# A four-layer attention and MoE kernel on eight cores: the input row loaded ahead of the tables, ScalarE's first copies and the graph transpose reordered, and the causal layer's keys and values computed in three other places

## The chip, the cores and the metric

The kernel runs on the eight cores of one Trainium2 chip, one launch, with no traffic between the cores. Each core has a TensorE (PE; its weight loads are listed as PEld), a VectorE (DVE), a ScalarE (ACT), a GpSimd (POOL) and a SyncE (SP), which here issues every load from memory. The metric is the device time of the slowest of the eight cores, in microseconds.

## The reference

A batch of 4 sequences (256 rows of 256) goes through four layers. Each layer is an attention-like mixer whose output is gated by a tanh and added to x, then a feed-forward part, added in the same way. Cut to what matters here:

```python
# layer 0 mixer: a learned graph over the context (top 76 of 256 per row)
sim = einsum('bhnd,bhmd->bnm', ctx@Wq.T, ctx@Wk.T) / (sqrt(d)*H)
A = sigmoid(sim) * (sim >= top_k(sim, 76)[..., -1:])
A = (A + swapaxes(A, -1, -2)) * 0.5          # the transpose of A is needed
x = x + tanh(g) * ((1-gamma)*layernorm(x) + gamma*A)
# layer 0 ffn: 16 experts, 6 taken per row, plus shared ones: y = silu(x@W1)*(x@W3)@W2
# layer 1 mixer ("latent"): 16 heads, weights that can be folded from the weights alone:
q_big = einsum('bshk,hkq->bshq', (x@Wq.T), w_kc_q)   # W_qr, w_kc_kv, W_kr, Wo likewise
# layer 1 ffn ("ternary"): w -> clip(round(w / mean(abs(w))), -1, 1) for three matrices
# layer 2 mixer ("shared"): 16 heads over the context, output Wc; ffn ("lora"): W_base + top-2 LoRA
# layer 3 mixer ("causal"): keys, values = split(ctx @ Wkv_expand.T); masked softmax; Wout
# layer 3 ffn ("adapter"): top 2 of 8 experts, relu(x@Wd+bd)@Wu + bu, weighted
```

Two things matter below. The keys and values of the last mixer depend on the context alone, so they can be computed at any time after their weights are there. The thresholds of the ternary weights need the sum of the absolute values of each whole matrix.

## The kernel before, in words

**Tiling.** Each core holds one half (128 rows) of one sequence, one row per partition, as `X` inside the tile `first`. All eight cores run the same program on different data. Weights arrive by DMA in the order in which SyncE's block issues them: `start` (context and layer 0's projections), `tables` (context for the rotary part, rotary tables, identity), `first` (X and the gates), `wkr1`, then four blocks `mix1` and four blocks `wq1` in turn, the experts in seven blocks, then the ternary matrices `w12` (L316) and `w3`, and the rest.

**Order.** Nothing is scheduled by a tool: every engine's instructions stand in the order in which its block is written, and engines wait for each other by semaphores. The eight PSUM banks are handed out by a list, `all_fills()`: each entry is a bank and a name, and the n-th filling of a bank waits until the one before it has been drained. `begin` and `end` on TensorE, `wait_filled` and `evacuate` on the readers use those numbers. `keep_busy(n, bank)` issues n products of the constant tile `ones` that nobody reads (L1080).

**Stages on TensorE.** (1) The graph scores `sim`, the rotary keys `kr` (L1106), `fold_keys` (L1019). (2) The folds of layer 1's weights: per n of 4, `fold_mixed` (L1040, L1043), `fold_mix` (L1052), `fold_query` (L1062), `fold_gather` (L1072), each waiting for ScalarE to empty the one before. Meanwhile VectorE works through ten rounds of max and replace for the top 76 and then makes A (`AM`). (3) The transpose of A (L1134), VectorE's addition to X and the layer norm, GpSimd's reciprocal root, `turn("moe")` (L976): the normalised X is transposed, then the router (L1145). (4) The MoE loop: `up(g)` (L1155) and `down(g)` (L1168) over seven groups of experts, with the tanh on ScalarE (L508) and the products on VectorE. In group 5 ScalarE also computes `weight_sums(0)` and `weight_sums(1)` (L502), the absolute sums of `w12`, as soon as `w12` has landed; TensorE adds them over the partitions in `weight_means` (L1177), which stands ahead of `up(6)`, and VectorE turns the first weights ternary (`signs`, L749 and L750) ahead of its part of group 6. (5) The latent attention. (6) `centred` weight products (L1009), `turn("ternary")` (L976), the ternary MLP (L1370, L1378). (7) `centred("wb")`, `causal_keys(0)` (L1203), the turn for the shared attention (L1423), its scores (L1246), exponents on ScalarE (L543), transposes (L1225), values and output; between its second and third pair of scores stand `causal_keys(1)` and `causal_values()` (L1203, L1211). (8) The lora job, (9) the causal attention, (10) the adapter job. In both jobs VectorE finds the two best experts from the logits `LG`, ScalarE takes the exponent `EX`, VectorE weights the rows into `HW`, TensorE transposes `HW`, ScalarE copies it out, and a last product gives y.

In the trace `early`, `WE`, `arena` are large tiles that hold several smaller ones by turns: the exponents and their transposes are in `WE`, the causal keys in `arena`, the values in `V`.

## Time and profile before

| | |
|---|---|
| time, median of 3 runs | 173.61 us (172.78 to 174.58) |
| the profiled execution's own time | 173.33 us |
| its span on the slowest core, core 0 | 171.1 us |
| spans of the eight cores | 167.4 to 171.1 us |
| mean granted TensorE clock of the cores | 0.962 to 0.985 of full speed |
| busy on core 0: PE, PEld | 91%, 72% |
| busy on core 0: DVE, ACT, POOL | 55%, 38%, 8% |
| loaded from memory per core | 22.90 MB |

The profiled execution took 2.2 us more than its slowest core's span; a predicted span has that added. A line of the chain or of a timeline gives the start in us from the span's beginning, the duration in us, the engine, and what it did; `x16` counts the instructions that are merged in it (an fp32 product shows as two). In brackets stands how long the engine had been idle and who released it.

### The profile page before, as it was taken

How to read it: one execution, taken by the hardware profiler on the slowest of the kernel's cores; microseconds unless marked ns; L12 is line 12 of the kernel's file. 1: busy time of each engine (PE TensorE's matmuls, PEld its weight loads, DVE VectorE, ACT ScalarE, POOL GpSimd, SP SyncE). 2: the span in 40 equal slices, each digit the busy share in tenths (PEclk: the TensorE clock that was granted, in tenths of full speed). 3: DMA queues.
4: the chain of work that ended last, by engine and by line, in shares of the span. 5: the costliest groups of instructions: out<-in, count | busy, mean ns of one | idle time of the engine just before them, and what ended most of it. 6: DMA issues, size and time to landing. Idle time of an engine off the chain costs nothing.

```text
span 171.1 us, 3329 instructions; the slowest of 8 cores (167.4 to 171.1 us)
## 1 busy us (share of the span) xinstructions
PE 155.9 (91%) x1282; PEld 123.4 (72%) x1282; DVE 94.8 (55%) x263; ACT 64.5 (38%) x184; POOL 14.3 (8%) x43
## 2 busy tenths in 40 slices
PE   7949898899999999899999989995999999899983
PEld 6727554799999987685767679873788777778671
DVE  0399942254523357855997551344577542788441
ACT  2333574321111074249771021039541022596020
POOL 2420010500000000400000010000000011210010
PEclk9987999999999999999999999999569999999996
DMA  4899999999999998791000000000000000000000
GB/s 110 249 309 318 321 354 336 334 345 330 352 313 337 212 395 293 156 256 49 4 0 0 6 0 0 0 0 4 0 0 4 0 0 0 6 0 4 0 2 31
DMA packets 6383, 23.24 MB, mean 136 GB/s; under 512 B 712, under 2 KB 2464, under 8 KB 5600
## 3 DMA queue, kind: packets, MB, share of 16 engines
q1 hardware_dynamic: 6368, 23.03, 42.6%
q8 instruction: 10, 0.16, 0.4%
q14 instruction: 5, 0.04, 0.1%
HBM read 22.90 MB, written 0.13 MB: 135 GB/s over the span
## 4 chain that ended last, share of the span: by engine, by line
PE 67%; DVE 15%; ACT 6%; issue 5%; DMA 3%; POOL 2%; SPq 1%; DVEq 0%; ACTq 0%; POOLq 0%
PE PS L1155 11%; PE PS L1080 5%; PE PS L1225 5%; PE PS L1168 5%; PE PS L1246 4%; PE PS L1370 3%; DMA first<-in_first 3%; PE PS L1261 3%; PE PS L1062 2%; PE PS L1305 2%; PE PS L1294 2%; PE PS L1279 2%; ACT less L502 2%; DVE arena L750 2%; PE PS L1241 2%
## 5 line engine op out<-in xcount | busy, mean ns | idle before, releaser
L1080 PE MATMUL PS<-ones 128*128 128x128 f32 x134 | 23.0, 306 | 1.1 <-DVE absum L683 1.1
L1155 PE MATMUL PS<-XT,WE 128*128 128x128 f32 x200 | 23.7, 276 | 0.0
L1155 PEld LDWEIGHTS PS<-XT,WE 128*128 128x128 f32 x200 | 23.2, 192 | 0.2
L1080 PEld LDWEIGHTS PS<-ones 128*128 128x128 f32 x134 | 19.3, 209 | 5.0 <-issue 3.7
L543 ACT ACTIVATE WE<-PS,NM,RS 128x256 f32<-128x256 f32 x32 | 17.6, 577 | 5.0 <-DVE NM L802 2.7
L808 DVE TENSOR_REDUCE NM<-PS 128x2 f32<-128x512 f32 x16 | 10.0, 684 | 10.4 <-PE PS L1246 10.4
L1225 PE MATMUL PS<-tables,WE 128*128 128x128 f32 x96 | 14.4, 295 | 1.0 <-ACT WE L543 0.6
L1225 PEld LDWEIGHTS PS<-tables,WE 128*128 128x128 f32 x96 | 11.9, 152 | 2.6 <-ACT WE L543 1.0
L818 DVE COPY WE<-PS 128x512 f32<-128x512 f32 x20 | 13.0, 675 | 1.5 <-PE PS L1225 1.5
L411 ACT ACTIVATE WE<-PS 128x512 f32<-128x512 f32 (+3 forms) x13 | 6.3, 494 | 18.6 <-PE PS L1225 8.8
L1168 PE MATMUL PS<-WE,early 128*128 128x256 f32 x50 | 12.2, 383 | 0.2 <-DVE early L785 0.2
L772 DVE SCALAR_TENSOR_TENSOR gated<-early,PS 128x512 f32<-128x512 f32 (+2 forms) x7 | 4.4, 630 | 13.4 <-ACT early L508 9.7
L508 ACT ACTIVATE early<-PS 128x512 f32<-128x512 f32 (+2 forms) x7 | 3.9, 551 | 21.1 <-PE PS L1155 21.1
L353 POOL TENSOR_TENSOR RS<-MV,eps 128x1 f32<-128x1 f32 x8 | 1.7, 210 | 119.6 <-DVE MV L648 119.6
L1168 PEld LDWEIGHTS PS<-WE,early 128*128 128x128 f32 x50 | 9.0, 190 | 1.7 <-DVE early L785 0.6
L1246 PE MATMUL PS<-arena,WE 32*128 32x256 f32 x64 | 7.6, 429 | 2.1 <-ACT V L411 1.8
L543 ACT ACTIVATE WE<-PS,NM 128x256 f32<-128x256 f32 x16 | 7.4, 486 | 4.1 <-DVE NM L808 4.0
L1246 PEld LDWEIGHTS PS<-arena,WE 32*128 32x128 f32 x64 | 5.0, 201 | 3.9 <-ACT V L411 2.2
L800 DVE TENSOR_REDUCE NM<-PS 128x4 f32<-128x1024 f32 (+1 forms) x5 | 5.0, 1006 | 3.9 <-PE PS L1241 3.9
L411 ACT ACTIVATE XT<-PS 128x256 f32<-128x256 f32 x6 | 2.3, 384 | 12.7 <-PE PS L999 10.3
L543 ACT ACTIVATION_READ_ACCUMULATOR WE<-PS,NM,RS 128x1 f32 x32 | 6.9, 217 | 0.0
L646 DVE BATCH_NORM_STATS2 BN<-first 128x6 f32<-128x256 f32 x8 | 3.4, 428 | 6.1 <-DMA first<-in_first 5.8
(211 smaller groups left out, 263.3 us busy)
## 6 DMA issues: line engine op xcount, KB each, us to landing
WE<-in_experts SPq DMA_DIRECT2D x5, 1536.0 KB, 29.1
arena<-in_out SPq DMA_DIRECT2D x4, 640.0 KB, 19.2
arena<-in_mix SPq DMA_DIRECT2D x4, 576.0 KB, 10.1
arena<-in_wq SPq DMA_DIRECT2D x4, 512.0 KB, 13.0
arena<-in_w SPq DMA_DIRECT2D x1, 1408.0 KB, 30.2
WE<-in_experts SPq DMA_DIRECT2D x1, 1152.0 KB, 17.0
WE<-in_experts SPq DMA_DIRECT2D x1, 768.0 KB, 37.7
arena<-in_w3T SPq DMA_DIRECT2D x1, 640.0 KB, 30.0
```

Of the source, the lines that this page charges most:

```text
L411: last = act.activation(dst, src(PS[:, bank, :]), ACT.Copy)
L543: last = act.activation(PR[:, n, k * S:(k + 1) * S], PS[:, bank, i * S:(i + 1) * S], ACT.Exp, bias=NM[:, n, k:k + 1], scale=1.0 if phase = ...
L800: link(dve.tensor_reduce(maximum, PS[:, at:at + banks, :].rearrange("p x (i s) -> p (x i) s", i=2), AX, ALU.max, negate=True))
L808: dve.tensor_reduce(NM[:, n, 2 * x:2 * x + 2], PS[:, bank, :].rearrange("p (i s) -> p i s", i=2), AX, ALU.max, negate=True).then_inc(raw_m ...
L818: dve.tensor_copy(by_pair(n, x), pair_in_bank(PS[:, bank, :])).then_inc(drained[bank], 1)
L1080: mm(PS[:, bank, 0:P], ones[:, :], ones[:, :], start=True, stop=True)
L1155: last = mm(PS[:, bank, f * P:(f + 1) * P], w[:, c, f * P:(f + 1) * P], XT[:, c, :], start=c == 0, stop=c == 1)
L1168: last = mm(PS[:, bank, 0:D], H[:, g % 2, f * P:(f + 1) * P], E_d[g][:, f, :], start=c0 + f == 0, stop=c0 + f == CH0 - 1)
L1225: last = pe.transpose(PS[:, bank, (2 * t + i) * P:(2 * t + i + 1) * P], PR[:, n, at:at + P], ident[:, :])
L1246: last = mm(at, (q3 if causal else XTP)[rows, j, :], keys, start=not causal, stop=not causal or i == 1, tile_position=(PAD * a, 0))
L1261: mm(PS[wide * e:wide * (e + 1), bank, at:at + P], DEN[:, n, j:j + 1].to_broadcast([P, wide]), ident[:, :], start=True, stop=True)
L1370: last = mm(PS[:, bank, at:at + P], w12[:, 2 * m + c, (2 * k + f) * P:(2 * k + f + 1) * P], XT[:, c, :], start=c == 0, stop=c == 1)
```

## The change

1. SyncE issues `first` ahead of `tables`.
2. On ScalarE the tanh of the graph scores (L458) and the addition of 1 (L461) move behind the copies of the rotary context (`kvT`) and of the first folded keys; the two tanh are each put ahead of one `mixed_out`.
3. On TensorE four filler products are taken out between the first folds, and the transpose of A moves from behind `fold_query(3)` to behind `fold_query(2)`, into bank 5. `turn("moe")` moves ahead of `fold_gather(3)`, with three filler products ahead of it where six were, and one behind it where two were.
4. `causal_keys(0)` moves ahead of `turn("ternary")`, `causal_keys(1)` takes its old place ahead of the shared turn, and `causal_values()` goes to the lora job, ahead of the turn, in place of two of three filler products. ScalarE's copies move with them. The shared attention's first transposes get four filler products where they had two.
5. In the adapter job `LR` (the rows with their bias, which the later weighting needs) is computed after the search for the two best instead of before it; the expert weights `SC` are transposed and copied by themselves, ahead of `HW`, and their product with `bu_3` is issued first.

TensorE, from the third `fold_query` (L1062) to the router (L1145), before:

```order
L1062 MATMUL PS<-arena,PM 64x256 x4
L1052 MATMUL PS<-tables,hidden 128x128 x2
L1072 MATMUL PS<-tables,less 128x128 x4
L1062 MATMUL PS<-arena,PM 64x256 x4
L1134 MATMUL PS<-tables,early 128x128 x2
L1072 MATMUL PS<-tables,less 128x128 x4
L1080 MATMUL PS<-ones 128x128 x6
L976 MATMUL PS<-tables,XN 128x128 x2
L1080 MATMUL PS<-ones 128x128 x2
L1145 MATMUL PS<-tables,XT 128x16 x2
```

and now, where the transpose of A is the row from `early` and the turn the row from `XN`:

```order
L1067 MATMUL PS<-arena,PM 64x256 x4
L1135 MATMUL PS<-tables,early 128x128 x2
L1057 MATMUL PS<-tables,hidden 128x128 x2
L1077 MATMUL PS<-tables,less 128x128 x4
L1067 MATMUL PS<-arena,PM 64x256 x4
L1085 MATMUL PS<-ones 128x128 x3
L977 MATMUL PS<-tables,XN 128x128 x2
L1077 MATMUL PS<-tables,less 128x128 x4
L1085 MATMUL PS<-ones 128x128
L1149 MATMUL PS<-tables,XT 128x16 x2
```

The transpose has gone up past three steps of the folds, and the last gather (`less`) has gone down past the turn.

TensorE in the shared attention, from its turn (L1423) to its first transposes (L1225), before:

```order
L1423 MATMUL PS<-tables,arena 128x128 x4
L1080 MATMUL PS<-ones 128x128 x2
L1246 MATMUL PS<-arena,WE 128x256 x8
L1203 MATMUL PS<-start,wk 128x256 x2
L1211 MATMUL PS<-wv,start 128x256 x2
L1246 MATMUL PS<-arena,WE 128x256 x4
L1080 MATMUL PS<-ones 128x128 x2
L1225 MATMUL PS<-tables,WE 128x128 x4
```

and now:

```order
L1426 MATMUL PS<-tables,arena 128x128 x4
L1085 MATMUL PS<-ones 128x128 x2
L1250 MATMUL PS<-arena,WE 128x256 x12
L1085 MATMUL PS<-ones 128x128 x4
L1229 MATMUL PS<-tables,WE 128x128 x4
```

The keys and values have left from between the scores, so that three pairs of scores stand in a row.

ScalarE at the same place, before: the copies of the causal keys (`arena`) and values (`V`) stand between the first and the second head group's exponents.

```order
L411 ACTIVATE WE<-PS 128x512 x2
L522 ACTIVATE arena<-PS 128x512
L543 ACTIVATE WE,DEN<-PS,NM 128x256 x4
L522 ACTIVATE arena<-PS 128x512
L411 ACTIVATE V<-PS 128x16x16 x2
L543 ACTIVATE WE,DEN<-PS,NM 128x256 x12
```

and now:

```order
L413 ACTIVATE WE<-PS 128x512 x2
L521 ACTIVATE arena<-PS 128x512
L542 ACTIVATE WE,DEN<-PS,NM 128x256 x16
L413 ACTIVATE WE<-PS 128x2x256
L413 ACTIVATE XT<-PS 128x256
L604 ACTIVATE EX<-LG,NMAX 128x8
L413 ACTIVATE V<-PS 128x16x16 x2
```

All sixteen exponents stand in a row, and the values are copied out behind the lora job's exponent.

The rest of the change, from the diff:

```diff
-FIRST_TURN = {"shared": 2, "causal": 4}
+FIRST_TURN = {"shared": 4, "causal": 4}
...
             sp.dma_start(start[:, :], a["start"]).then_inc(context_loaded, 16)
+            sp.dma_start(first[:, :], a["first"]).then_inc(first_loaded, 16)
             sp.dma_start(tables[:, :], a["tables"]).then_inc(tables_loaded, 16)
-            sp.dma_start(first[:, :], a["first"]).then_inc(first_loaded, 16)
...
             gate_factors()
-            for i in range(2):
-                wait_filled(act, "sim", i)
-            act.wait_ge(bank_read, 1)
-            for i in range(2):
-                last = act.activation(sg[:, i, :], sim[i], ACT.Tanh, scale=0.5 / HD)
-            last.then_inc(tanh_edges, 1)
-            act.wait_ge(tanh_edges, 2)
-            act.activation(sg, sg, ACT.Copy, bias=1.0).then_inc(edges_ready, 1)
...
             evacuate(("kr", 0), (kvT[:, :], lambda ps: ps[:, 0:S]))
             keys_out(0)
             keys_out(1)
-            mixed_out(0)
-            mixed_out(1)
+            act.wait_ge(bank_read, 1)
+            for i in range(2):
+                wait_filled(act, "sim", i)
+                act.activation(sg[:, i, :], sim[i], ACT.Tanh, scale=0.5 / HD).then_inc(tanh_edges, 1)
+                mixed_out(i)
             mix_out(0)
+            act.wait_ge(tanh_edges, 3)
+            act.activation(sg, sg, ACT.Copy, bias=1.0).then_inc(edges_ready, 1)
...
             fold_keys(0)
-            keep_busy(3, 6)
+            keep_busy(1, 6)
             fold_mixed(0)
-            keep_busy(2, 6)
             fold_mixed(1)
...
             centred("ra", ra_2)
+            causal_keys(0)
             turn("ternary")
...
             centred("wb", wb_2)
-            causal_keys(0)
+            causal_keys(1)
...
             def turn_raw(phase, before):
-                in_wait(phase, 0)
+                if phase == "lora":
+                    causal_values()
+                    keep_busy(1, FREE)
+                else:
+                    in_wait(phase, 0)
                 wait_drained(pe, before, "y", 0)
...
                     keep_busy(6, mixed)
+                    pe.wait_ge(chosen_ready, 2)
+                    chosen = begin(phase, "chosen", 0)
+                    end(pe.transpose(PS[0:E3, chosen, 0:P], SC[:, 0:E3], ident[:, :]), phase, "chosen", 0)
+                    begin(phase, "mixed", 0)
                     pe.wait_ge(weighted, 1)
-                last = pe.transpose(PS[:, mixed, 0:P], HW, ident[:, :])
-                if not lora:
-                    last = pe.transpose(PS[0:E3, mixed, P:2 * P], SC[:, 0:E3], ident[:, :])
-                end(last, phase, "mixed", 0)
-                keep_busy(2, FREE)
+                end(pe.transpose(PS[:, mixed, 0:P], HW, ident[:, :]), phase, "mixed", 0)
+                if lora:
+                    keep_busy(2, FREE)
+                else:
+                    wait_drained(pe, phase, "chosen", 0)
+                    begin(phase, "y", 0)
+                    mm(PS[:, bank, 0:D], WT, bu_3[0:E3, :], start=True, stop=False)
                 wait_drained(pe, phase, "mixed", 0)
...
+                end(mm(PS[:, bank, 0:D], HWT, bt_2 if lora else wu_3, start=False, stop=True), phase, "y", 0)
```

## Rows read from the trace of the kernel before

**Rows 1.** All cores: span, mean granted TensorE clock; slowest and fastest core.
```profile
core 0: 171.1 us, clock 0.962
...
core 7: 167.4 us, clock 0.982
```

**Rows 2.** The page's 40 slices: busy share of the DMA engines, in tenths.
```profile
DMA  4899999999999998791000000000000000000000
```

**Rows 3.** Timeline of core 0, TensorE: start, us, instruction, idle before and releaser.
```profile
11.10 1.74 PE L1019 MATMUL PS<-kvT,arena 64*64 64x256 f32 x16 [2.68 <-ACT kvT L411]
```

**Rows 4.** Core 0, third block of in_mix: its issue; KB and us to landing.
```profile
4.53 0.91 SPq L300 DMA_DIRECT2D arena<-in_mix  x1
...
arena<-in_mix SPq DMA_DIRECT2D x1, 576.0 KB, 11.6
```

**Rows 5.** The chain that ended last, 19 to 32 us: start, us, what.
```profile
19.54 0.59 PE PS L1040 x8
...
25.06 1.04 PE PS L1062 x8
...
28.50 0.38 PE PS L1134 x2
...
31.64 0.44 PE PS L976 x2
```

**Rows 6.** Load of w12: issue and landing on core 0, then on core 7.
```profile
25.92 0.61 SPq L316 DMA_DIRECT2D arena<-in_w  x1
...
arena<-in_w SPq DMA_DIRECT2D x1, 1408.0 KB, 30.2
...
23.58 0.61 SPq L316 DMA_DIRECT2D arena<-in_w  x1
...
arena<-in_w SPq DMA_DIRECT2D x1, 1408.0 KB, 34.3
```

**Rows 7.** First weight sum on core 0 and core 7; TensorE ahead of it, core 0.
```profile
60.04 1.48 ACT L502 ACTIVATE less<-arena 128x1536 f32<-128x1536 f32 x1
...
57.90 1.48 ACT L502 ACTIVATE less<-arena 128x1536 f32<-128x1536 f32 x1
...
61.13 1.89 PE L1168 MATMUL PS<-WE,early 128*128 128x256 f32 x8
```

**Rows 8.** Core 0, TensorE: before the ternary turn; and the causal keys.
```profile
99.84 0.39 PE L1009 MATMUL PS<-WE,less_mean 128*128 128x72 f32 x2
...
100.36 0.44 PE L976 MATMUL PS<-tables,XN 128*128 128x128 f32 x2
...
111.16 1.13 PE L1203 MATMUL PS<-start,wk 64*128 64x256 f32 x4
```

**Rows 9.** Core 0, TensorE in the shared attention: the third pair of scores.
```profile
118.55 1.13 PE L1246 MATMUL PS<-arena,WE 32*128 32x256 f32 x8 [1.80 <-ACT V L411]
```

**Rows 10.** The chain: shared attention's first scores and end, then the causal one's.
```profile
113.57 1.14 PE PS L1246 x13
...
135.39 0.50 DVE first L675
...
145.31 1.11 PE PS L1246 x13
...
161.72 0.48 DVE L675 SCALAR_TENSOR_TENSOR first<-PS,TG,first 128x256 f32<-128x256 f32 x1 [0.86 <-PE PS L1294]
```

**Rows 11.** 112 to 136 us on core 0 and core 7: PEclk is third from the end.
```profile
112.00:136.00 24.00, 21.78 (x205) 16.38 (x204) 13.90 (x32) 10.35 (x38) 0.00 (x0) 0.86 0.00 1
...
112.00:136.00 24.00, 21.77 (x216) 17.04 (x210) 15.23 (x44) 10.28 (x39) 0.89 (x2) 0.93 0.01 1
```

**Rows 12.** Core 0: the lora router's logits; the adapter's copies and last product.
```profile
137.69 0.23 DVE L891 TENSOR_SCALAR LG<-PS,RS 128x8 f32<-128x8 f32 x1 [0.51 <-POOL RS L354]
...
166.54 0.42 ACT L411 ACTIVATE early<-PS 128x128 f32<-128x128 f32 x2 [1.44 <-PE PS L1405]
...
167.64 0.69 PE L1414 MATMUL PS<-WE,early 8*128 8x256 f32 x2
```

More of the change, by code:

```diff
@@ L76, in all_fills @@
     order += [(bank, ("fold", name[:-1], int(name[-1]))) for bank, name in folds]
-    order += [(4, ("graph", 0)), (0, ("fold", "gather", 3)), (3, ("moe", "turn", 0)), (7, ("moe", "router", 0))]
+    order += [(5, ("graph", 0)), (0, ("fold", "gather", 3)), (3, ("moe", "turn", 0)), (7, ("moe", "router", 0))]
     for g in range(NG):
@@ L596, in _ @@
             turn_out("ternary")
+            causal_keys_out(0)
             for k in range(3):
@@ L907, in job @@
                 link(dve.match_replace(REP[:, 0:14], T8[:, :], LG[:, :], TAKEN))
+                if not lora:
+                    dve.scalar_tensor_tensor(LR[:, 0:n], rows, RS[:, :], bdr_3[:, 0:n], ALU.mult, ALU.add) \
+                        .then_inc(drained[bank], 1)
                 dve.wait_ge(exp_ready, m + 1)
[L909 to L910 removed]
+                last = dve.scalar_tensor_tensor(SC[:, 0:8], REP[:, 0:8], TAKEN, EX[:, 0:8], ALU.is_equal, ALU.mult,
+                                                accum_out=SU[:, :])
+                last.then_inc(chosen_ready, 1)
+                dve.wait_ge(chosen_ready, m + 1)
                 by_row = [P, experts, n // experts]
@@ L1135, in _ @@
             end(last, "graph", 0)
+            fold_mix(3)
+            fold_gather(2)
+            fold_query(3)
+            keep_busy(3, 4)
+            turn("moe")
             fold_gather(3)
-            keep_busy(6, 5)
-            turn("moe")
-            keep_busy(2, 5)
+            keep_busy(1, 4)
             pe.wait_ge(router_loaded, 16)
@@ L1315, in attention @@
                 scores(phase, 1)
-                if phase == "shared":
-                    causal_keys(1)
-                    causal_values()
                 if phase == "latent":
```

41 lines of the change are left out of this document (14 added, 27 removed).

## The prediction, made before the changed kernel ran

> **What bounds the kernel now.** I read the cores first, then the DMA share over the span, then the chain of waits, and at each place that the diff touches the timeline. The cores do the same work, yet one ends at 171.1 us and another at 167.4, and the slower one has the lower granted clock [rows 1]. The DMA engines are full from the second slice to the fifteenth, about 4 to 64 us [rows 2]: in that time a transfer lands when the bytes ahead of it have passed, whenever it was issued. The chain runs through TensorE for most of the span, so an edit counts if it removes an idle time of TensorE, work on it, or a clock loss. Of the first there are two: 2.68 us ahead of the first folded keys, which wait for ScalarE's copy of the rotary context [rows 3], and 1.80 us in the shared attention, where the third pair of scores waits for its banks until ScalarE has copied the causal values [rows 9]. All times below are on the profiled execution, 173.33 us for a span of 171.1, so a span gets 2.2 us added; it stands 0.3 us under the median of 173.61.
>
> **The start and the folds (parts 1 to 3).** ScalarE no longer has two tanh and the addition of 1 ahead of the copy that the keys wait for, and four filler products go. The wait of 2.68 us [rows 3] bounds the first, from 0 to 2.7. But the folds then meet their loads. The third block of in_mix is issued at 4.53 and lands 11.6 us later, at 16.1 [rows 4]; its products start at 19.54 [rows 5]. So the folds can come forward by 3.4 us at most, and I take that whole. `tables` now goes behind `first` and lands later by at most the wait it is meant to remove; neither decides, as shown further down.
>
> Then the transpose of A. It stands at 28.50, and `turn("moe")` follows at 31.64 [rows 5]: 3.14 us for VectorE's addition, the norm, GpSimd's root and the scaling, with the gather and six fillers beneath. Now it starts where the third query fold ends, 25.06 + 1.04 = 26.10, and the turn can follow at 29.24, 2.4 us earlier. In its shadow stand a transpose pair like its own 0.38, a gather of twice that, a query fold of 1.04 and three fillers: 2.2 us and the fillers, inside 3.14. The last gather then stands between the turn and the router, where one filler and the wait for the turn's copy stood: 0 to 0.76, taken 0.25. MoE starts 3.4 + 2.4 - 0.25 = 5.5 us earlier.
>
> **Where that gain stops.** In group 5 ScalarE sums w12, and it can't before w12 has landed. On core 0 it lands at 25.92 + 30.2 = 56.1, on core 7 at 23.58 + 34.3 = 57.9 [rows 6]. It was issued 2.3 us earlier on core 7 and landed 1.8 later: an earlier issue doesn't help. Core 0 starts its first sum at 60.04, core 7 at 57.90, straight on the landing [rows 7]. Behind that sum are, in order, the second sum, `weight_means`, `up(6)` on TensorE and the signs on VectorE ahead of the last group. So with the change core 0 gains 60.04 - 56.1 = 3.9 of its 5.5 us, and core 7 gains nothing before this point. So the slowest core will be another one. This wait also leaves TensorE idle. Core 0 ends down(4) at 61.13 + 1.89 = 63.0 [rows 7], now 57.5; the means come 3.2 us (two sums of 1.48 with their read-outs) after the landing, at 59.3 to 61.1. That is 1.8 to 3.6 us without work.
>
> **The ternary turn (part 4).** `causal_keys(0)` takes 1.13 us of TensorE where I have a price for it. The products ahead of the turn end at 99.84 + 0.39 = 100.23 and the turn starts at 100.36 [rows 8], so only 0.13 is hidden: 1.0 late at worst, 0.93 taken. `causal_keys(1)` takes the other one's place and costs nothing while the norm for the shared turn runs above it, as it did for its predecessor; without that cover, 1.1.
>
> **The shared attention.** From the first scores to the end it takes 135.39 - 113.57 = 21.8 us on core 0, and the causal attention, the same sequence without copies in the middle and with its masks in addition, 161.72 - 145.31 = 16.4 [rows 10]. I take the causal one's length: 5.4 us less on core 0. Of this, clock is the larger part. From 112 to 136 us core 0's mean granted clock is 0.86, core 7's 0.93 [rows 11]. Between the levels of 1.2 and 2.4 GHz that is 24 x 0.14 = 3.4 and 24 x 0.07 = 1.7 us lost. So core 7 saves 5.4 - 1.7 = 3.7, if its clock stays up. The bounds: on either core no less than the idle 1.80 [rows 9], and on core 0 no more than 6, if it goes without the causal one's masks too.
>
> **The jobs.** In lora the values' four products, priced as the keys' at 1.13, replace two fillers ahead of the turn. The logits there wait for GpSimd's root and not for TensorE [rows 12], so part of it is covered: 0 to 0.7, taken 0.3. In adapter ScalarE copies twice in 0.42 and the last two products take 0.69 [rows 12]; now one copy and one product, half of each, are done while HW is weighted: 0.21 + 0.35, and 0.1 for LR; -0.65, between -0.3 and -0.9.
>
> **The sum.** Core 0: 171.1 - 3.9 + 0.93 - 5.4 + 0.3 - 0.65 = 162.4. Core 7: 167.4 + 0.93 - 3.7 + 0.3 - 0.65 = 164.3. Core 7 decides. Its landing at 57.9 is the latest that I read; for the latest of eight in another run I take 57.3, which makes 163.7. To this comes the clock. After an idle 1.80 us in the shared attention [rows 9] cores 0 and 7 both lost clock, 3.4 and 1.7 us; the new idle time on the core with the latest w12 is as long or longer. I take the smaller loss, 1.6, since up(6) and down(5) run beside VectorE's signs. Span 165.3, **time 167.5 us**.
>
> The granted clock says this by itself: an idle stretch here was followed by the low level [rows 9, 11]. The Trainium skill (TensorE: Matmul & The Clock Gate, HAM oscillation) has the rule against this change: a wait for a DMA between bursts of matmuls puts the clock back, and the burst behind it starts slow. By that rule every core that waits for w12 pays, by the row alone perhaps not; the sum would be 167.5 by the one and 165.9 by the other.
>
> **Rivals.**
> - *No clock loss behind the wait for w12* (25%). For it: TensorE is dense through the MoE groups ahead of it, unlike in the shared attention. Span 163.7, time 165.9.
> - *A long or a second clock loss* (22%): the loss is core 0's 3.4 instead of 1.6, or the shared attention keeps losing 1.7 to 3.4. Against it stands the causal attention, at the same density in 16.4 us. 167.5 + 1.8 to + 3.4 = 169.3 to 170.9.
> - *w12 is no wall* (5%): it lands as early as it is issued, and core 0 keeps its 5.5 us. 171.1 - 5.5 + 0.93 - 5.4 + 0.3 - 0.65 = 160.8, time 163.0. Core 7's early issue and late landing speak against it [rows 6].
> - *The reordered start brings nothing*, as tables come too late and the keys still wait. Then the graph's move alone remains, 2.15 us: core 0's sum starts at 57.9, which is where core 7's is bound anyway, and core 0 ends at 171.1 - 2.15 + 0.93 - 5.4 + 0.3 - 0.65 = 164.1. The time is that of the forecast without the extra clock loss. This is why I don't need the early terms exactly; 3% for something else cancelling the rest.
> - *Slower* (3%): the idle time at w12 drops the clock and it stays down through the latent attention, as the work there is a string of short waits. T us at the low level cost T/2 where TensorE is the bound. From 165.9 it takes over 15 us of it to pass 173.6; with 20 us, the time is 175.9. Core 0's longest loss, 3.4, is under 7 us at the low level [rows 11].
>
> **How the numbers follow.** The forecast has 42%, with 166.7 to 168.4 as its own range. From the no-loss case (165.0 at its lower end, with w12 at 56.7 and the jobs' better bound) to most of the long loss is 165.0 to 170.6; outside are w12 as no wall, the slower case and the end of the long loss. A measurement of this kernel tells about 1% (1.7 us) from no change. Faster by more: forecast, no loss, long loss and no wall, 94%; within 1%: 3%; slower: 3%.
>
> **What would show it.** w12's landing unchanged at 55.7 to 58 us while its issue is at about 21; ScalarE's first sum right behind it on every core; TensorE idle by 1 to 3.6 us ahead of weight_means; the ternary turn of core 0 at 100.36 - 3.9 + 0.93 = 97.4; three pairs of scores in a row and a clock of 1.00 in the shared attention, 16 to 17 us long; and the slowest core being one with a late w12. Wrong would be: folds not forward by 3 us, sums starting before 55 us, or a clock under 0.95 in the shared attention.

## The result and the profile after

| | before | after |
|---|---|---|
| time, median of 4 runs | 174.04 us (172.78 to 174.58) | 165.53 us (164.66 to 167.34) |
| ratio after / before | | 0.9504, 95% interval 0.9426 to 0.9583 |
| the profiled execution | 173.33 us | 164.66 us |
| spans of the eight cores in it | 167.4 to 171.1 us | 160.4 to 162.5 us |

The change takes 8.5 us off. The forecast was 167.5 with a range of 165.0 to 170.6; the median lies 2.0 us under it and inside the range, 0.5 us from its lower end. It lies outside the forecast's own band of 166.7 to 168.4, and in that of the rival without a clock loss, 165.0 to 165.9. The profiled execution is the quickest of the four. In each of the other three, two to four cores have a mean clock of 0.990 or less; this is taken up below. The ratios, here and below, leave out executions more than 1.5% above their kernel's quickest, such as the one of 167.34 us here and one of 182.26 us in run 6, in which cores 0 and 1 had mean clocks of 0.84 and 0.85.

The fences that follow are from the trace of the changed kernel, on core 5, its slowest, unless a sentence says otherwise. Its line numbers differ from those of before by up to five; each kernel's rows go by its own. First the cores, which answer to [rows 1]:

```profile
core 2: 160.4 us, clock 0.993
...
core 5: 162.5 us, clock 0.999
```

The spans now lie within 2.1 us of each other, and no core is under a mean clock of 0.993. The page's slices, for [rows 2], with the granted clock above the DMA share:

```profile
PEclk9999999999999999999999999999999999999999
...
DMA  4999999999999999984000000000000000000000
...
GB/s 98 261 294 311 333 341 330 351 343 336 330 356 333 293 350 334 287 212 162 4 0 0 2 4 0 0 0 4 0 0 4 0 0 0 6 0 4 0 2 32
```

A slice is 4.06 us here and was 4.28 us before. The DMA engines are full from the second slice to the seventeenth, 4 to 69 us; before, their share fell below 0.9 in the sixteenth, at 64 us. They carry the same 22.90 MB, and are all but idle from the twentieth slice on, as before. The chain (start, us, what), for [rows 4, 5, 6]:

```profile
4.56 10.81 DMA arena<-in_mix
...
15.41 0.66 PE PS L1045 x8
...
21.91 35.23 DMA arena<-in_w
```

Two pieces of it are now loads: in_mix ahead of the third block's products (L1045), until 15.37, and w12 from its issue at 21.91 to its landing at 57.14. Where [rows 5] has the later folds and the transpose of A, the chain now runs through a load. TensorE in the start (start, us, instruction, and in brackets the idle time and who ended it), for [rows 3, 5]:

```profile
8.61 1.09 PE L1024 MATMUL PS<-kvT,arena 64*64 64x256 f32 x16
...
22.16 1.08 PE L1067 MATMUL PS<-arena,PM 128*64 128x256 f32 x8 [1.12 <-DMA arena<-in_wq]
...
23.18 0.44 PE L1135 MATMUL PS<-tables,early 128*128 128x128 f32 x2
...
26.39 0.44 PE L977 MATMUL PS<-tables,XN 128*128 128x128 f32 x2
```

The folded keys start at 8.61, and at 10.01 on core 0, where they started at 11.10 before. The third query fold waits 1.12 us for the weights it multiplies, and the transpose of A stands right behind it. The MoE's turned context follows at 26.39, where it stood at 31.64 on core 0 of before. It soon meets one more load, the experts' second block. ScalarE and TensorE around w12, for [rows 6, 7]:

```profile
57.16 1.49 ACT L501 ACTIVATE less<-arena 128x1536 f32<-128x1536 f32 x1 [1.10 <-DMA arena<-in_w]
...
57.05 1.89 PE L1172 MATMUL PS<-WE,early 128*128 128x256 f32 x8
...
60.40 0.38 PE L1181 MATMUL PS<-absum,ones 128*128 128x2 f32 x2 [1.46 <-ACT less L501]
```

ScalarE starts the first sum at 57.16, on the landing. TensorE ends the fifth group's last product at 57.05 + 1.89 = 58.94 and waits 1.46 us for the sums. On the eight cores the first sum starts between 55.28 and 57.16 (before: between 57.41 and 60.04), and TensorE waits between 0.53 and 1.97 us. The ternary turn, for [rows 8]:

```profile
97.29 1.13 PE L1207 MATMUL PS<-start,wk 64*128 64x256 f32 x4
...
98.35 0.44 PE L977 MATMUL PS<-tables,XN 128*128 128x128 f32 x2
```

`causal_keys(0)` starts at 97.29, and the turn follows at 98.35. The shared attention, for [rows 9, 10], with its end on VectorE:

```profile
111.55 2.00 PE L1250 MATMUL PS<-arena,WE 32*128 32x256 f32 x24 [0.24 <-ACT WE L413]
...
114.59 0.66 PE L1229 MATMUL PS<-tables,WE 128*128 128x128 f32 x4
...
126.76 1.13 PE L1215 MATMUL PS<-wv,start 64*128 64x256 f32 x4
...
126.94 0.48 DVE L674 SCALAR_TENSOR_TENSOR first<-PS,TG,first 128x256 f32<-128x256 f32 x1 [0.86 <-PE PS L1298]
```

All three pairs of scores stand in one row, with 24 instructions where there were 16 and 8, and the wait for the values' copy is gone. From the first scores to the combination it takes 126.94 - 111.55 = 15.39 us. The values' products stand at 126.76, in the lora job. The window for [rows 11], PEclk third from the end:

```profile
112.00:136.00 24.00, 23.58 (x241) 17.91 (x234) 15.93 (x48) 10.33 (x40) 1.47 (x4) 1.00 0.00 1
```

And the jobs, for [rows 12]: the lora router's logits, the kernel's last combination, and the adapter's first copy, of the chosen weights alone:

```profile
129.81 0.23 DVE L890 TENSOR_SCALAR LG<-PS,RS 128x8 f32<-128x8 f32 x1 [0.50 <-PE PS L1390]
...
159.66 0.48 DVE L674 SCALAR_TENSOR_TENSOR first<-PS,GR,first 128x256 f32<-128x256 f32 x1 [1.55 <-PE PS L1418]
...
157.88 0.27 ACT L413 ACTIVATE early<-PS 8x128 f32<-8x128 f32 x1 [0.79 <-PE PS L1407]
```

### The profile page after: what moved, and what is told of

Its sections match the earlier page's. It is cut to its first block, busy times and chain, and to the rows that moved or that the text cites. A ratio compares the mean times of both kernels' runs of the same rounds, so it can differ in the third digit from the quotient of the medians.

```text
span 162.5 us, 3290 instructions; the slowest of 8 cores (160.4 to 162.5 us)
## 1 busy us (share of the span) xinstructions
PE 149.1 (92%) x1262; PEld 117.8 (72%) x1262; DVE 94.0 (58%) x263; ACT 64.5 (40%) x184; POOL 14.3 (9%) x43
## 3 DMA queue, kind: packets, MB, share of 16 engines
HBM read 22.90 MB, written 0.13 MB: 142 GB/s over the span
## 4 chain that ended last, share of the span: by engine, by line
PE 46%; DMA 28%; DVE 14%; issue 4%; ACT 2%; SPq 2%; POOL 1%; DVEq 0%; POOLq 0%
DMA arena<-in_w 22%; DMA arena<-in_mix 7%; PE PS L1229 5%; PE PS L1085 5%; PE PS L1372 3%; PE PS L1250 3%; DVE arena L749 3%; PE PS L1265 3%; PE PS L1309 2%; PE PS L1298 2%; PE PS L1283 2%; PE PS L1245 2%; PE PS L1035 2%; PE PS L1380 2%; DVE NM L799 2%
## 5 line engine op out<-in xcount | busy, mean ns | idle before, releaser
L1085 PE MATMUL PS<-ones 128*128 128x128 f32 x114 | 19.6, 302 | 1.1 <-DVE absum L682 1.1
L1085 PEld LDWEIGHTS PS<-ones 128*128 128x128 f32 x114 | 16.2, 205 | 4.8 <-issue 3.5
L1229 PE MATMUL PS<-tables,WE 128*128 128x128 f32 x96 | 13.2, 277 | 1.0 <-ACT WE L542 0.6
L1229 PEld LDWEIGHTS PS<-tables,WE 128*128 128x128 f32 x96 | 10.6, 141 | 3.0 <-ACT WE L542 1.2
L413 ACT ACTIVATE WE<-PS 128x512 f32<-128x512 f32 (+3 forms) x13 | 6.3, 496 | 15.4 <-PE PS L1229 6.1
L707 DVE MAX8 g<-early 128x8 f32<-128x256 f32 x18 | 6.7, 413 | 0.0
L1250 PE MATMUL PS<-arena,WE 32*128 32x256 f32 x64 | 6.3, 393 | 0.3 <-ACT WE L413 0.2
L710 DVE MATCH_REPLACE8 early<-g,early 128x256 f32<-128x256 f32 x16 | 6.4, 407 | 0.0
```

What stands on the lines that cost most here:

```text
L413: last = act.activation(dst, src(PS[:, bank, :]), ACT.Copy)
L707: in_turn(dve.max(g8[:, i, :], work[:, i, :]))
L710: in_turn(dve.match_replace(work[:, i, :], g8[:, i, :], work[:, i, :], LOW))
L1085: mm(PS[:, bank, 0:P], ones[:, :], ones[:, :], start=True, stop=True)
L1229: last = pe.transpose(PS[:, bank, (2 * t + i) * P:(2 * t + i + 1) * P], PR[:, n, at:at + P], ident[:, :])
L1250: last = mm(at, (q3 if causal else XTP)[rows, j, :], keys, start=not causal, stop=not causal or i == 1, tile_position=(PAD * a, 0))
```

## The experiments

Twelve kernels ran, each beside the kernel before, whose median was 172.8 to 173.2 us each time. Ratios are to that. Diffs are against the changed kernel except where another is named.

**1. Part 4 alone, put into the kernel before**

```diff
--- before.py
-FIRST_TURN = {"shared": 2, "causal": 4}
+FIRST_TURN = {"shared": 4, "causal": 4}
...
+            causal_keys(0)
             turn("ternary")
...
-                if phase == "shared":
-                    causal_keys(1)
-                    causal_values()
...
             centred("wb", wb_2)
-            causal_keys(0)
+            causal_keys(1)
...
+                if phase == "lora":
+                    causal_values()
+                    keep_busy(1, FREE)
```

> Part 4 of the change alone on the kernel before: keys and values of the causal layer spread over three places, four fillers ahead of the shared attention's first transposes. Theory (the shared attention loses its idle 1.80 us and with it the clock loss): from its first scores to its end 15.4 us on every core at a granted clock of 1.00, where core 0 had 21.8; ternary turn 0.9 later, lora 0.5 longer; core 0 gives 171.1 - 6.4 + 0.9 + 0.5 = 166.1 span, 168.3 us of time, about 5.5 under the kernel before. Rival (the clock loss of the shared attention comes from something else, as its products of 32 rows): only the idle time goes, 2.2 us, and time stays at 172 to 173 with a clock under 0.95 there.

Measured: 168.31 us (168.13 to 168.44), ratio 0.9732 (0.9695 to 0.9770). The shared attention takes 15.4 us on every core, and the clock is full in it; slowest core, core 7:

```profile
112.00:136.00 24.00, 23.35 (x235) 18.01 (x235) 15.90 (x47) 11.58 (x42) 1.22 (x3) 1.00 0.01 1
```

**2. Parts 1 to 3 alone**

```diff
--- before.py
+            sp.dma_start(first[:, :], a["first"]).then_inc(first_loaded, 16)
             sp.dma_start(tables[:, :], a["tables"]).then_inc(tables_loaded, 16)
-            sp.dma_start(first[:, :], a["first"]).then_inc(first_loaded, 16)
...
-            keep_busy(3, 6)
+            keep_busy(1, 6)
             fold_mixed(0)
-            keep_busy(2, 6)
...
-            fold_mix(3)
-            fold_gather(2)
-            fold_query(3)
             for i in range(2):
                 wait_drained(pe, "sim", i)
             bank = begin("graph", 0)
```

> Parts 1 to 3 alone on the kernel before: load order, ScalarE's order, fewer fillers, the graph's transpose amid the folds. Theory (the load of w12 is a wall at 55 to 58 us): MoE starts 5 us earlier, the first weight sum starts at 55.3 to 57.5 on every core, TensorE idles 0.5 to 3 us ahead of the means; the clock loss in the shared attention stays, so the slowest core is at 57.2 + 111.0 = 168.2, time 170.4, 3.5 under the kernel before. Rival (no wall, the gain goes all the way through): 171.1 - 5.5 = 165.6, time 167.8.

Measured: 171.23 us (170.3 to 174.0), ratio 0.9884 (0.9819 to 0.9949). All eight cores lose clock in the shared attention; core 0:

```profile
112.00:124.00 12.00, 10.20 (x73) 7.77 (x73) 6.71 (x14) 8.19 (x35) 0.00 (x0) 0.72 0.01 1
```

The forecast by the wall was 170.4 and the rival's, with no wall, 167.8. The first sum starts at 55.69 to 56.99 us on the eight cores, straight on the landing. So part 4 alone gives 4.8 us and the start alone 1.9. In the changed kernel core 0's turned context comes 5.7 us earlier than before (31.64 to 25.95), and the means behind w12 only 3.35 us earlier (63.26 to 59.91).

**3. `tables` ahead of `first` again**

```diff
-            sp.dma_start(first[:, :], a["first"]).then_inc(first_loaded, 16)
             sp.dma_start(tables[:, :], a["tables"]).then_inc(tables_loaded, 16)
+            sp.dma_start(first[:, :], a["first"]).then_inc(first_loaded, 16)
```

> The changed kernel with tables issued ahead of first again. Theory (everything ahead of the wall at w12 has slack): time as the changed kernel's, 165.5 within 0.7, though the folds may start up to 1.5 us later. Rival (the order of the first loads is worth its shift in full): 166.5 to 167.5.

Measured: 166.82 us (166.39 to 168.46), ratio 0.9638 (0.9593 to 0.9684). Cores 0 and 6 show the low clock behind the wait for w12. Their spans are 164.2 and 163.5 us, those of the others 160.9 to 161.8. Core 0, 60 to 68 us:

```profile
60.00:68.00 8.00, 6.94 (x34) 5.83 (x36) 3.69 (x9) 2.86 (x5) 0.00 (x0) 0.79 0.96 345
```

Expected was 165.5 within 0.7, and that missed; the time is the rival's, but not by the rival's reason. The turned context comes 0.6 us later in the mean of the eight cores (26.55 and 25.94), ahead of the wait for w12, and the cores without a loss have the spans of the changed kernel. What this run showed is the loss behind w12, which the profiled execution of the changed kernel doesn't have. Whether the swap makes it more frequent isn't shown.

**4. w12 issued ahead of the last block of the experts' weights**

```diff
-            for g in range(NG):
+            for g in range(NG - 1):
                 experts(g)
...
             sp.dma_start(w12[:, :, 0:H1], a["w12"]).then_inc(mlp_loaded, 16)
+            experts(NG - 1)
```

> The changed kernel with the load of w12 issued ahead of the last block of experts (768 KB) instead of behind it. Theory (the wall): w12 lands 2.3 us earlier, at about 54.5; the sums then start straight behind the tanh of group 5, at 55 to 56; the idle time ahead of the means shrinks from 0.5 to 2 us to about 0.3, and the time falls by 1.2 to 1.7 us, to 164. The last experts land at 57, ahead of up(6) at 58.8. Rival (the sums aren't what the end waits for, or the last experts become the wait): no change or up to 1 us slower.

Measured: 162.93 us (162.49 to 163.28), ratio 0.942 (0.9386 to 0.9455), the lowest median of all. Core 0, the first sum and the wait ahead of the means:

```profile
54.97 1.48 ACT L502 ACTIVATE less<-arena 128x1536 f32<-128x1536 f32 x1
...
58.20 0.38 PE L1182 MATMUL PS<-absum,ones 128*128 128x2 f32 x2 [0.24 <-ACT less L502]
```

The wait is 0.24 or 0.25 us on all eight cores. Their spans are 160.1 to 160.9 us, and in four executions no core has a mean clock under 0.993. I had expected 1.2 to 1.7 us. Between the two profiled executions it is 1.7 (164.66 to 162.98), between the medians 2.6. The rest fits the clock losses that the other executions of the changed kernel have by their mean clocks; where in the span those fell, no trace shows.

**5. w12 issued late, behind w3 and the last keys' and values' weights**

```diff
-            sp.dma_start(w12[:, :, 0:H1], a["w12"]).then_inc(mlp_loaded, 16)
...
             sp.dma_start(wv_3[:, :], a["wv_3"]).then_inc(kv3_loaded, 16)
+            sp.dma_start(w12[:, :, 0:H1], a["w12"]).then_inc(mlp_loaded, 16)
```

> The changed kernel with the load of w12 issued behind w3 and the last keys' and values' weights (about 1 MB more ahead of it on the core). Theory 1 (the first weight sum is set by the bytes that are queued ahead of w12, and a longer idle time ahead of it makes clock losses behind it more frequent): w12 lands at 59 to 60 us instead of 57.1, TensorE waits 3.5 to 5 us ahead of the weight sums instead of 1.5, the spans grow by 2 to 3 us to about 164.5 to 165.5, some cores show a granted clock under 0.95 in the 4 us behind the wait, and the median is 167.5 to 168.5. Theory 2 (a clock loss there has nothing to do with the length of the wait): the spans grow by the same 2 to 3 us and no more cores lose clock behind the wait than in the changed kernel. Rival (w12 isn't what the weight sums wait for): no change, 165.5.

Measured: 170.08 us (169.47 to 170.65), ratio 0.9822 (0.9754 to 0.989). Core 0, the sum, the means and the 8 us from 62 us on:

```profile
59.71 1.48 ACT L501 ACTIVATE less<-arena 128x1536 f32<-128x1536 f32 x1 [4.66 <-DMA arena<-in_w]
...
62.95 0.58 PE L1181 MATMUL PS<-absum,ones 128*128 128x2 f32 x2 [5.02 <-ACT less L501]
...
62.00:70.00 8.00, 7.05 (x27) 6.46 (x28) 3.40 (x8) 2.74 (x5) 0.00 (x0) 0.57 0.64 222
```

w12 is on time for a sum at 59.71, as expected, and TensorE waits 5.02 us. On all eight cores, with waits of 3.65 to 5.05 us, the clock goes to 0.5 behind it (64 to 66 us). On core 0 it takes from the means at 62.95 to the MoE's combination 8.16 us, where core 5 of the changed kernel takes 5.46: 2.7 us for the clock alone. That is why the time went 4.6 us up and not the 2 to 3 that I had expected.

**6. The transpose of A behind the folds again**

```diff
+            fold_mix(3)
+            fold_gather(2)
+            fold_query(3)
             for i in range(2):
                 wait_drained(pe, "sim", i)
             bank = begin("graph", 0)
...
-            fold_mix(3)
-            fold_gather(2)
-            fold_query(3)
             keep_busy(3, 4)
```

> The changed kernel with the transpose of the graph's output back behind the last fold of the queries, as before. Theory (the prediction's): the experts begin about 2.2 us later, but the first weight sum waits for w12 anyway; TensorE's wait there was 0.5 to 2.0 us on the cores, mean 1.4, so 0.8 us of the 2.2 is left on the path: the span grows by 0 to 1.0 us, the wait ahead of the weight sums falls to 0.3 or less on most cores, and the median is 165.2 to 166.5. Rival (the gain of moving the graph goes through in full): the spans grow by 2.2 us and the median is 167.7. A second rival: the shorter idle time leaves no clock loss behind it, and the median is the same or lower, 164.7 to 165.5.

Measured: 167.75 us (166.83 to 182.26), ratio 0.967 (0.9576 to 0.9764). The wait ahead of the means is 0.24 us on all cores, as the theory has it, and the time is 2.2 us up, as the rival has it. The trace says how both can be. Core 3, fillers, the MoE's turned context and the 6 us from 30 us on:

```profile
27.18 0.83 PE L1085 MATMUL PS<-ones 128*128 128x128 f32 x6
...
30.12 0.69 PE L977 MATMUL PS<-tables,XN 128*128 128x128 f32 x2 [2.10 <-DVE XN L655]
...
30.00:36.00 6.00, 5.88 (x28) 5.88 (x29) 2.01 (x13) 1.81 (x5) 1.42 (x2) 0.50 1.01 346
```

TensorE stands idle for 2.10 us ahead of the turned context, on every core, and on core 3 the clock is then 0.50 for 6 us. Six of eight cores lose clock between 28 and 36 us. The two without a loss (1 and 5) reach the means at 59.34 and 59.86, no later than the changed kernel does.

**7. The order of run 6, with the idle time filled**

```diff
-            keep_busy(3, 4)
+            keep_busy(10, 4)
             turn("moe")
```

> The run with the graph's transpose behind the folds had 167.75 us: TensorE idled 2.10 us ahead of the experts' turned context, and on six of eight cores the granted clock was then at half speed for about 4 us (28 to 36 us). Here the same order, with seven more filler multiplications (about 1.9 us of matmuls on ones) in that idle time. Theory (the idle time calls the clock loss, and only the clock loss makes the late graph dearer; the 2.2 us themselves are hidden by the wait for w12): no granted clock under 0.95 at 28 to 36 us on any core, spans of 161 to 163.5, a median of 165.0 to 166.2, as in the changed kernel. Rival (the delay itself is on the path): 167.5 with the clock at full. Second rival (the fillers push the turned context back by more than they fill): 166.5 to 167.5 with full clock.

Measured: 165.35 us (164.86 to 165.94), ratio 0.9575 (0.9502 to 0.9649): the changed kernel's time again. Core 1, the same places:

```profile
27.14 2.40 PE L1085 MATMUL PS<-ones 128*128 128x128 f32 x20
...
30.07 0.44 PE L977 MATMUL PS<-tables,XN 128*128 128x128 f32 x2 [0.54 <-DVE XN L655]
...
30.00:36.00 6.00, 5.83 (x50) 5.74 (x51) 2.97 (x15) 2.10 (x6) 1.42 (x2) 1.00 1.00 338
```

Twenty filler instructions where six were, an idle time of 0.54 us, and the clock is 1.00 on all eight cores at 28 to 36 us. So w12 hides most of the 2.2 us that the earlier transpose of A gives, and what its removal cost in run 6 was clock. It doesn't hide all of it: the means come 0.6 us later in the mean of the eight cores than in the changed kernel (60.30 and 59.67), and on core 1, whose turned context is the latest, the first sum starts at 58.46, 2.8 us behind the landing at 55.65. No core has a mean clock under 0.993 in any of the four executions, which took 164.86 to 165.94 us; the changed kernel's one execution like that took 164.66. The two medians agree because the changed kernel's other executions lose clock.

**8. The causal values back inside the shared attention**

```diff
-    order += [(0, ("centred", "wb", 0)), (6, ("k3", 1)), (7, ("shared", "turn", 0))]
+    order += [(0, ("centred", "wb", 0)), (6, ("k3", 1)), (7, ("shared", "turn", 0)), (4, ("v3", 0))]
...
                 exponents(phase, 0)
+                if phase == "shared":
+                    causal_values_out()
...
                 scores(phase, 1)
+                if phase == "shared":
+                    causal_values()
```

> The changed kernel with the causal layer's values (matmuls and evacuation) back inside shared attention, behind the second block of scores, as before; the keys stay in the two transitions. Theory (what the stage loses is ScalarE's evacuations between its exponents, keys and values about equally, and the idle time that costs the clock): the shared stage, first scores to y, is 16.9 to 17.6 us instead of 15.4, the lora transition 0.4 to 0.6 shorter; a median of 166.5 to 167.3, and no clock loss in the stage. Rival (the values alone leave an idle time of 1.8 us of TensorE there and with it the clock loss): a granted clock of 0.5 for 2 to 6 us on most cores at 112 to 124 us, 168.5 to 170. Rival (it is the keys alone): 165 to 165.7.

Measured: 170.5 us (169.51 to 171.72), ratio 0.9883 (0.9788 to 0.9978). I had expected keys and values to cost about equally, and 166.5 to 167.3 us; that missed. The rival that the values alone bring back both the wait and the loss held, its 168.5 to 170 being a little low. Cores 0 and 5 also lose clock behind w12. Six of eight cores lose clock in the shared attention. Core 6, one of the two that don't, first scores, third pair and end, then core 0's window:

```profile
109.80 1.26 PE L1247 MATMUL PS<-arena,WE 32*128 32x256 f32 x16 [0.24 <-ACT WE L413]
...
114.29 1.13 PE L1247 MATMUL PS<-arena,WE 32*128 32x256 f32 x8 [2.17 <-ACT V L413]
...
128.39 0.48 DVE L675 SCALAR_TENSOR_TENSOR first<-PS,TG,first 128x256 f32<-128x256 f32 x1 [0.86 <-PE PS L1295]
...
112.00:124.00 12.00, 9.58 (x66) 7.52 (x64) 6.26 (x11) 7.40 (x29) 0.00 (x0) 0.86 0.01 1
```

Without a loss the stage takes 128.39 - 109.80 = 18.6 us. Core 6 of the kernel before also had none, here its window of 112 to 136 us:

```profile
112.00:136.00 24.00, 21.71 (x227) 17.09 (x226) 15.65 (x46) 11.06 (x41) 0.89 (x2) 1.00 0.01 1
```

Its stage took 18.6 us too, from 113.34 to 131.97, with the keys inside as well. So the values are the whole 3.2 us, and with the values inside, the keys' move gives nothing. The third pair of scores wants bank 4, which the values hold until ScalarE copies them behind four exponents.

**9. The values inside, in bank 6, on top of run 11**

```diff
-    order += [(0, ("centred", "wb", 0)), (6, ("k3", 1)), (7, ("shared", "turn", 0))]
+    order += [(0, ("centred", "wb", 0)), (6, ("k3", 1)), (7, ("shared", "turn", 0)), (6, ("v3", 0))]
...
                 scores(phase, 2)
+                if phase == "shared":
+                    causal_values()
                 turned(phase, 0)
```

> The run with w12 ahead of the last experts' weights and the signs of w3 behind the normalisation (163.05 us), with the causal values' matmuls and evacuation back inside shared attention, between the third block of scores and the turned weights, but in PSUM bank 6, which nothing else wants there until the turned weights, in place of bank 4 as before, which the third block of scores wants. Theory (the whole price of the values in that stage, 3.2 us and the clock loss, was TensorE's wait for bank 4, that is for ScalarE's copy behind the first group's exponents; ScalarE's and TensorE's own time for them is next to nothing): the shared stage, first scores to y, 15.4 to 16.0 us, no clock under 0.95 there, the lora transition 9.9 us instead of 10.5, a median of 162.4 to 163.2. Rival (ScalarE's 0.7 us between the exponents is what cost: the stage waits for it whatever the bank): 18.6 us for the stage and idle times of 2 us with the clock at half on most cores, 167.5 to 169. Between them (the copy delays the second group's exponents, and each group after it): 16.0 to 16.6 us, 163.3 to 164.

Measured: 165.3 us (165.03 to 165.68), ratio 0.9538 (0.9492 to 0.9583), 2.2 us worse than run 11. Theory, rival and the case between them all missed. Core 2, without a loss, and core 0's window:

```profile
108.88 2.00 PE L1247 MATMUL PS<-arena,WE 32*128 32x256 f32 x24 [0.24 <-ACT WE L414]
...
113.37 1.16 PE L1082 MATMUL PS<-ones 128*128 128x128 f32 x8 [1.43 <-ACT V L414]
...
126.40 0.48 DVE L676 SCALAR_TENSOR_TENSOR first<-PS,TG,first 128x256 f32<-128x256 f32 x1 [0.86 <-PE PS L1295]
...
112.00:118.00 6.00, 4.83 (x26) 4.08 (x26) 3.07 (x6) 4.77 (x22) 0.00 (x0) 0.72 0.00 0
```

The scores do stand in one row again. But bank 6 is wanted next by the first turned weights and the fillers ahead of them, and TensorE waits 1.43 to 1.45 us on every core for the same copy. The stage takes 17.5 us without a loss; five of eight cores have one. Bank 4 was the place of the wait, not its cause. The copy comes behind the first group's exponents, and in both banks that were tried something of the attention's own wants the place by then.

**10. The adapter as before**

```diff
-                    evacuate((phase, "chosen", 0), (WT, lambda ps: ps[0:E3, 0:P]))
-                    evacuate((phase, "mixed", 0), (HWT, lambda ps: ps[:, 0:P]))
+                    evacuate((phase, "mixed", 0), (HWT, lambda ps: ps[:, 0:P]), (WT, lambda ps: ps[0:E3, P:2 * P]))
...
-                    mm(PS[:, bank, 0:D], WT, bu_3[0:E3, :], start=True, stop=False)
+                    mm(PS[:, bank, 0:D], HWT, wu_3, start=True, stop=False)
+                    last = mm(PS[:, bank, 0:D], WT, bu_3[0:E3, :], start=False, stop=True)
```

> The changed kernel with the adapter's last stage as before (the chosen weights and the mixed context in one bank, evacuated together, wu_3 ahead of bu_3; without the fifth part). Theory: the stretch from the last combination to the end of the kernel is 6.7 us instead of 5.8, and the median 166.3 to 166.6 (0.9 us more). Rival (the difference of 0.9 us between the two traces is scatter, and the stretch is set by VectorE's chain): 165.5, with the stretch at 5.8 to 6.1.

Measured: 167.19 us (165.81 to 168.63), ratio 0.9629 (0.9541 to 0.9717). The last stretch, core 6:

```profile
154.22 0.48 DVE L671 SCALAR_TENSOR_TENSOR first<-PS,TG,first 128x256 f32<-128x256 f32 x1 [0.86 <-PE PS L1293]
...
160.95 0.48 DVE L671 SCALAR_TENSOR_TENSOR first<-PS,GR,first 128x256 f32<-128x256 f32 x1 [2.18 <-PE PS L1411]
```

From combination to combination 160.95 - 154.22 = 6.73 us, on every core, where the changed kernel has 153.84 to 159.66, 5.82 us. So 0.9 us of the 1.7 in the medians is shown; the rest is within what the losses behind w12 scatter.

**11. On top of run 4, the first signs of w3 behind the normalisation**

```diff
                 values_out(phase, 2)
-                if latent:
-                    signs(w3[:, 0:3, :].rearrange("p a b -> p (a b)"), 2)
...
             normalise()
+            signs(w3[:, 0:3, :].rearrange("p a b -> p (a b)"), 2)
```

> The changed kernel with w12's load issued ahead of the last block of the experts' weights, and in the mixture the signs of w3's first three blocks taken behind the normalisation in place of ahead of the last head group's values. Theory: w12_early's 162.93 less the 0.36 us that TensorE waited for the evacuation behind the sign work: 162.5, and the wait for the last head group's values under 0.1 us. Rival (VectorE is full there, and the sign work then delays what comes behind the normalisation by as much): 162.9 to 163.2.

Measured: 163.05 us (162.49 to 164.65), ratio 0.9405 (0.9333 to 0.9476). The wait of run 4 is gone, core 0 of each, first run 4, then this:

```profile
91.46 1.13 PE L1296 MATMUL PS<-PM,WE 128*128 128x256 f32 x4 [0.36 <-DVE WE L826]
```

```profile
90.86 2.25 PE L1295 MATMUL PS<-PM,WE 128*128 128x256 f32 x8
```

From the latent turn to the ternary turn it takes 30.46 us instead of 30.84, yet the time isn't lower than run 4's. Expected was 162.5, and the median is the rival's, 162.9 to 163.2. The spans of all cores, over all executions but the profiled one, are 0.4 us shorter in the mean than run 4's (159.8 and 160.2), so the gain is there on the cores and too small for the slowest of eight to show. In the profiled execution core 7 lost clock at 14 to 20 us in addition.

**12. The fillers ahead of the shared attention's first transposes back to two**

```diff
-FIRST_TURN = {"shared": 4, "causal": 4}
+FIRST_TURN = {"shared": 2, "causal": 4}
```

> The changed kernel with the number of filler multiplications ahead of shared attention's turn back at 2 from 4. Theory: nothing on the path, the spans as in the changed kernel (160.4 to 163.4), median 165.0 to 166.2. Rival (the fillers keep the clock up over the transition): granted clock under 0.95 at 108 to 114 us on some cores, and a median 1 to 2 us higher.

Measured: 165.52 us (164.5 to 168.4), ratio 0.9572 (0.9478 to 0.9665): no effect on the median, and a clock of 1.00 from 110 to 128 us on every core. The fillers stand behind the scores, so 110 to 128 is the window that matters, more than the 108 to 114 of the expectation. The profiled execution is the one of 168.4 us; what it lost, it lost behind w12.

## Why the prediction was right, and where it missed

By its own steps, on core 5 unless another core is named:

1. **The start.** "MoE starts 5.5 us earlier": on core 0 the turned context came 5.7 us earlier, 31.64 to 25.95, and the first product with the experts' weights 5.4, 33.04 to 27.61. Its two parts held as well: the third block of folds 3.3 us forward, where 3.4 was taken, and 2.4 for the transpose. The load of in_mix bound the folds, as said; that of in_wq, which cost core 5 another 0.74 and 1.12 us, was not named. Not foreseen was the next load. On core 0 TensorE waits 0.85 us for the experts' second block, and core 5's page row shows it:

```profile
L1159 PE MATMUL PS<-XT,WE 128*128 128x128 f32 x200 | 23.7, 276 | 1.0 <-DMA WE<-in_experts 0.9
```

2. **w12 as a wall.** It was one. The first sums started on the landing, and the latest was 57.16 where 57.3 was taken. On core 0 w12 was issued 3.3 us earlier than before (25.92 to 22.66) and landed 0.5 us later (56.12 to 56.65). With 768 KB less ahead of it, it landed at 53.70 (run 4), with 896 KB more at 59.69 (run 5). Run 7 shows the wall from the other side: of 2.2 us of later work 0.6 came through. The Trainium skill (DMA: Bandwidth & Descriptors, Queues, rings and completion order) has it that each DMA engine takes its ring's descriptors, the entries of its list of transfers, in order. These three landings agree with that.
3. **The clock loss behind the wait, 1.6 us on the slowest core: the term that missed.** In the profiled execution no core has it, so that one did what the rival with no loss says (165.9, of which 1.0 is point 5). It is real in other kernels with the same wait. I counted the profiled executions of the changed kernel and of runs 2, 3, 8, 10 and 12. Of the 33 cores with waits of 0.4 to 1.76 us ahead of the means none lost clock there, of the 14 with 1.80 to 3.11 us seven did; in run 5 all eight. Six of the seven took 6.6 us from the means to the combination instead of 5.46, so 1.2 us, and one 2.5 (after 2.87 us of waiting, in run 12's execution of 168.4 us). So 1.6 was somewhat more than the usual loss, and taking it as certain on the slowest core was wrong. The wait I had worked out was 1.8 to 3.6 us and came to 0.5 to 2.0, since TensorE reached it later than 57.5, on core 0 at 58.4, for the experts' block of point 1, and since the latest landing was 57.1 and not 57.9. The rule of the Trainium skill (TensorE: Matmul & The Clock Gate, HAM oscillation), that the burst behind a wait for a DMA starts slow, agrees with run 5 on every core. At the changed kernel's own waits, 0.53 to 1.97 us, it did not hold: all eight cores went on at the upper level.
4. **The ternary turn**, +0.93: from the latent turn to the ternary one 30.85 us against 29.99, +0.86.
5. **The shared attention's length**, 16.4: measured 15.39, the second mis-sized term, by 1.0 us. It isn't clock, as run 1 has 15.4 too. The prediction named the causal layer's masks as what its yardstick had in excess, and kept that for a bound. That bound was too narrow as well: core 0 saved 6.4 us (21.82 to 15.38) where "no more than 6" was said, and the sign "16 to 17 us long" missed.
6. **Lora**, +0.3: from the shared attention's end to the causal scores 10.48 us against 9.92 [rows 10], +0.56; in run 8, without the values there, it is 9.92 again. **Adapter**, -0.65: -0.92, just outside its bound of -0.9; run 10 gives it back in full. These two misses are alike in size and cancel in the sum, which is luck.
7. **The slowest core**, said to be one with a late w12: core 5, with the latest sum.

Core 7 adds up as w12 -1.0, ternary turn +0.9, shared attention -4.9 (20.25 to 15.39), lora +0.6, adapter -0.9: together -5.4, and 167.4 - 162.0 = 5.4. Core 0: -3.35, +0.85, -6.4, +0.55, -0.95, together -9.3, and 171.1 - 161.8 = 9.3.

Against the profiled 164.66 the forecast was 2.8 us high: 1.6 for the loss, 1.0 for the attention, 0.1 for the latest landing, 0.1 for the rest. The median of all runs is 0.9 nearer to the forecast, since in the other executions one core or another does lose clock by its mean; the forecast's range held, but its main case did not.

What stays open: whether the keys, alone inside the attention, would have cost anything. `causal_keys(0)` costs 0.9 us ahead of the ternary turn, and no run had the keys inside and the values out. ScalarE's new order and the fillers taken out of the first folds ran only together with the rest of the start. Where the untraced executions of the changed kernel lose their clock isn't shown, only that run 4, without the wait, has no such loss in four executions. Why of two cores with the same wait only one loses clock isn't settled either.

## What to carry to other kernels

Before work is moved forward, look for the load that the next stage can't start without, and ask when it lands, not when it is issued. Here the start's 5.7 us gave 1.9, and one load put ahead of another gave 2.6 more. A copy on a second engine that stands behind that engine's long work is cheap only where nobody wants its bank; here taking it out of the attention shortened that stage by 3.2 us, and on core 0 by another 3.2 of clock. And a removed idle time is worth more than its length where the clock used to fall behind it, which filler products can also prevent: run 7, with seven more of them than run 6, was 2.4 us quicker.

## What the runs showed of the hardware

- Idle times of 1.4 to 2.2 us of TensorE can each be followed by the low clock of 1.2 GHz, on some cores and not on others with the same program: at 113 us after 1.43 us on five of eight (run 9), ahead of the MoE after 2.10 us on six of eight (run 6), in the shared attention after 2.17 us on six of eight (run 8). That makes cores with the same program differ by 1.2 to 3 us. In all eight profiled executions in which a core lost clock at one of these places or behind w12, the slowest core was one that did.
- The same length of idle time wasn't equally dear in all places. After dense work, ahead of the means, none of 33 waits of 0.4 to 1.76 us was followed by it; in the shared attention one of 1.43 us was, on most cores.
- With all eight cores loading and multiplying, the slowest moved 293 to 356 GB/s from the fifth slice to the sixteenth, with the granted clock at its upper level beside it.
